# An LSTM step's input projection, made in column tiles directly in the step's PSUM bank

**Trace summary.** How to read it: one execution, slowest core, us unless ns; L and a number is a source line. 1 busy time by engine, 2 the same in 40 slices (tenths; PEclk the granted TensorE clock), 3 DMA queues, 4 the chain that set the end, 5 groups by cost and what they waited for, 6 DMA issues and landing times.

```text
span 765.3 us, 21434 instructions
## 1 busy us (share of the span) xinstructions
PE 721.9 (94%) x7974; PEld 321.6 (42%) x7974; DVE 483.9 (63%) x1466; ACT 320.8 (42%) x724; POOL 75.8 (10%) x138
## 2 busy tenths in 40 slices
PE   1659999999999999999999999999999999999985
PEld 0224444444444444444444444444444444444432
DVE  7996665656666666656665666566666666665543
ACT  1863443444344344443434343443434343433332
POOL 1000010101010100101010101010101011010101
PEclk9989999999999999999999999999999999999999
DMA  8932333333333333333333333333333333323220
GB/s 288 219 77 70 91 83 81 76 79 86 88 91 85 82 76 78 79 93 82 93 82 78 78 77 85 89 89 89 79 79 78 78 92 82 96 71 79 66 51 15
DMA packets 69508, 67.55 MB, mean 88 GB/s; under 512 B 15185, under 2 KB 47953, under 8 KB 68465
## 3 DMA queue, kind: packets, MB, share of 16 engines
q1 hardware_dynamic: 69490, 67.31, 35.8%
HBM read 25.24 MB, written 8.39 MB: 44 GB/s over the span
## 4 chain that ended last, share of the span: by engine, by line
PE 89%; DVE 6%; issue 4%; ACT 1%; DMA 0%; SPq 0%; POOL 0%; POOLq 0%; DVEq 0%
PE gates L619 45%; PE xp L636 43%; PE trp L659 2%; DVE wh_part L436 1%; DVE w_max L402 1%; ACT if_act L349 0%; DVE xw L494 0%; DMA h_in<-in_cond_dram 0%; DVE hT L522 0%; ACT tc L356 0%; DVE x_max L458 0%; DVE c L512 0%; DVE h_part L518 0%; DVE fc L506 0%; DVE x_part L470 0%
## 5 line engine op out<-in xcount | busy, mean ns | idle before, releaser
L636 PE MATMUL xp<-wx_part,xT 128*128 128x512 f16 x1536 | 358.2, 384 | 10.4 <-DVE xw L494 8.3
L619 PE MATMUL gates<-wh_part,hT 128*32 128x512 f16 x6144 | 355.0, 380 | 6.2 <-DVE hT L522 5.2
L636 PEld LDWEIGHTS xp<-wx_part,xT 128*128 128x128 f16 x1536 | 141.3, 99 | 218.6 <-issue 67.4
L619 PEld LDWEIGHTS gates<-wh_part,hT 128*32 128x32 f16 x6144 | 152.4, 96 | 162.5 <-DVE hT L522 9.5
L349 ACT ACTIVATE if_act<-gates,gate_unscale 128x256 f32<-128x256 f32 x128 | 60.6, 473 | 311.1 <-PE gates L619 308.3
L506 DVE TENSOR_TENSOR fc<-if_act,c 128x128 f32<-128x128 f32 x128 | 37.4, 292 | 192.4 <-ACT if_act L349 192.4
L292 POOL TENSOR_TENSOR out_buf<-h,x_res 128x128 f32<-128x128 f32 x128 | 71.6, 559 | 649.2 <-DVE h L526 649.2
L341 ACT ACTIVATE gates<-seeds,seed_scale 128x512 f32<-128x512 f32 x127 | 86.1, 678 | 34.5 <-DMA seeds<-xw 34.5
L494 DVE SCALAR_TENSOR_TENSOR xw<-xp,xw_scale,bias_all 128x512 f32<-128x512 f32 x128 | 92.0, 720 | 7.2 <-DVE xw_scale L486 7.1
L518 DVE SCALAR_TENSOR_TENSOR h_part<-tc,o_act 128x128 f16<-128x128 f32 x127 | 37.0, 291 | 47.7 <-ACT tc L356 47.7
L356 ACT ACTIVATE tc<-c 128x128 f32<-128x128 f32 x128 | 39.6, 309 | 54.5 <-DVE c L512 54.5
(11 more groups left out here) (52 smaller groups left out, 188.9 us busy)
## 6 DMA issues: line engine op xcount, KB each, us to landing
seeds<-xw SPq DMA_DIRECT2D x512, 64.0 KB, 2.0
x_in<-in_x_dram SPq DMA_DIRECT2D x128, 64.0 KB, 1.9
x_res<-in_x_dram SPq DMA_DIRECT2D x128, 64.0 KB, 2.0
out_dram<-out_buf SPq DMA_DIRECT2D x128, 64.0 KB, 1.7
wx_raw<-in_L_cond_Wx_dram SPq DMA_DIRECT2D x4, 1024.0 KB, 8.7
wh_raw<-in_L_cond_Wh_dram SPq DMA_DIRECT2D x16, 256.0 KB, 17.5
h_in<-in_cond_dram SPq DMA_DIRECT2D x1, 64.0 KB, 1.9
h_units<-h_part SPq DMA_DIRECT2D x4, 16.0 KB, 11.6
```

Source lines behind the costliest of these rows:

```text
L619: last = nc.tensor.matmul(bank[Q * j:Q * j + Q, :], hT[:, half, a, m, :], wh_part[:, w, m, j, :], start=start and (a, w, m) == (HI, HI, 0) ...
L636: last = nc.tensor.matmul(xp[j % 2][:, :], xT[:, n % 2, a, k, :], wx_part[:, w, k, j, :], start=(a, w, k) == (HI, HI, 0), stop=(a, w, k) = ...
```

**Starting point.**

| What | Before |
|---|---|
| Median time | 766.72 us |
| Span of the profiled execution | 765.3 us |
| PE busy | 721.9 us, 94% of the span |
| DVE busy | 483.9 us, 63% |
| ACT busy | 320.8 us, 42% |
| Chain that ended last: PE, DVE, issue | 89%, 6%, 4% |
| Recurrent matmuls (6144) | 355.0 us busy |
| x product matmuls (1536) | 358.2 us busy |
| Transposes on PE (256) | 35.3 us busy |

**Reference program.**

```python
xW = einsum('ntd,dg->ntg', x, Wx) + b
def step(carry, xw_t):
    prev_h, prev_c = carry
    a = xw_t + prev_h @ Wh
    i = sigmoid(a[:, :H]); f = sigmoid(a[:, H:2*H])
    o = sigmoid(a[:, 2*H:3*H]); g = tanh(a[:, 3*H:])
    next_c = f * prev_c + i * g
    next_h = o * tanh(next_c)
    return (next_h, next_c), next_h
c0 = zeros
out = x + all next_h, in the order of the 128 steps
```

**Patch.** x is loaded in chunks of eight steps in the layout (unit group, batch), as h has it. VectorE takes the chunk's maximum, transposes it in 32 x 32 blocks, and ScalarE and VectorE split it. TensorE then makes the projection of a step with the recurrent product's form, 48 matmuls into four column tiles, and writes it into the gate bank of that step, seven steps ahead, on top of a bias that ScalarE has put there eight steps ahead. The transposes on TensorE, the evictions of the x product, and the moves of seeds are gone. All eight PSUM banks are gate banks. At the start seven steps are projected before the first recurrent product, and VectorE rescales their banks ("fix") once the scale of h is known. In the last 16 steps the nine projections that remain are spread out; the filler matmuls are gone.

```diff
+            def seed(i, s):
...
+                    act.wait_ge(o_ready, HALVES * (step_of(i, s) - CH + 1))
+                    act.activation(banks(s), bias_units[:, :, :], ACT.Copy,
+                                   scale=seed_scale[:, k % 2:k % 2 + 1]).then_inc(seeded, 1)
...
-                if not isinstance(i, int) or RING * i + s + 2 < T:
-                    seed(i, s + 2)
-                if s % TB == 1:
-                    take_turned(i, s // TB + AHEAD_TURN)
+                seed(i, s + CH)
+                if r in (4, 5):
+                    x_hi(i, k + 2, r - 4)
...
+            def x_turn_half(i, k, half):
...
+                    piece = nc.vector.transpose(
+                        x_turn[:, HB * half:HB * half + HB, :, :].rearrange("p t m b -> p (t m b)"),
+                        x_raw[:, k % 2, HB * half:HB * half + HB, :].rearrange("p t c -> p (t c)"))
...
+            def fix(s):
+                dve.wait_ge(x_done, max(s + 1, AHEAD))
+                nc.vector.scalar_tensor_tensor(
+                    out=banks(s), in0=banks(s), scalar=first_ratio[:, :], in1=bias_first[:, :, :],
+                    op0=ALU.mult, op1=ALU.add).then_inc(fixed, 1)
...
-                take_product(i, *divmod(s + AHEAD_PRODUCT, J))
-                if r == 0:
-                    x_hi(i, n + AHEAD_SPLIT)
-                if r == 1:
-                    x_lo(i, n + AHEAD_SPLIT)
-                if r == 3:
-                    x_scales(i, n + AHEAD_SPLIT + 1)
+                if known(i) and now < CH - 2:
+                    fix(now + 2)
+                if known(i) and now < 2:
+                    x_lo(0, 1, now)
+                if r < 2:
+                    x_max_half(i, k + 2, r)
+                if r == 1:
+                    step_scales(i, k + 1)
+                if r in (2, 3):
+                    x_turn_half(i, k + 2, r - 2)
+                if r == 3:
+                    x_scales(i, k + 2)
+                if r in (5, 6):
+                    x_lo(i, k + 2, r - 5)
...
+            fix(0)
+            fix(1)
+            for half in range(2):
+                x_turn_half(0, 1, half)
+            x_scales(0, 1)
+            for m in range(M):
+                weight_lo(wh_raw, wh_part, wh_scale, m, wh_hi_ready, wh_lo_ready)
...
+            def x_product(s, f, a, b, m):
+                for j in range(J):
+                    to = bank(s, f)[Q * j:Q * j + Q, :]
+                    last = nc.tensor.matmul(
+                        to, x_part[:, s // CH % 2, a, s % CH, m, :], moving(wx_part, b, m, j, f),
+                        start=False, stop=False, skip_group_check=True)
+                return last
...
+            def x_half(i, s, f):
...
+                if f == 0 and (not known(i) or now >= CH):
+                    pe.wait_ge(seeded, now - CH + 1)
+                if f == 0 and r % HB == 0:
+                    pe.wait_ge(x_lo_ready, 2 * chunk_of(i, k) + r // HB + 1)
+                for a, b in ((HI, HI), (HI, LO), (LO, HI)):
+                    for m in range(M):
+                        last = x_product(s, f, a, b, m)
...
             def step(i, s):
...
-                pe.wait_ge(hT_hi_ready, nxt + 1)
-                recurrent(gates[(s + 1) % BANKS], (s + 1) % 2, False,
-                          lambda: pe.wait_ge(hT_lo_ready, nxt + 1)).then_inc(gates_done, 1)
+                if not (known(i) and step_of(i, s) == 0):
+                    recurrent(i, s)
+                for f in range(HALVES):
+                    x_half(i, s + AHEAD, f)
```

More of the change, by code:

```diff
@@ L28 @@
 Q = 32
[L29 to L38, removed]
+M = 4
+CH = 8
+BODY = 2 * CH
+HALVES = 1
+BANKS = 8
+AHEAD = 7
+HI, LO = 0, 1
+MID = 7
+TOP = 14
+TINY = 2.0 ** -40
 ONE_EXP = 1 << 23
+EXP_BITS = 0x7F800000
 SUM_SHRINK = 14
-WARM = 7
-HI, LO = 0, 1
 OUT_FREE = 16
 H_FREE = 2
-PRODUCTS = ((HI, HI), (HI, LO), (LO, HI))
 def lstm_kernel(nc: bass.Bass, x: bass.AP, h0: bass.AP, wx: bass.AP, wh: bass.AP, bias: bass.AP,
@@ L131, in lstm_kernel @@
         hT = sb("hT", [P, 2, 2, M, B], F16)
[L132 to L143, removed]
+        x_res = sb("x_res", [P, 2, CH, P], F32)
@@ L144, in lstm_kernel @@
+        out_buf = sb("out_buf", [P, 2, CH, P], F32)
+        zeros = sb("zeros", [P, GC], F16)
+        gates = ctx.enter_context(nc.psum_tensor("gates", [P, BANKS, GC], F32))
+        wx_in = [sem(f"wx_in{m}") for m in range(M)]
+        wh_in = [sem(f"wh_in{m}") for m in range(M)]
         h0_loaded = sem("h0_loaded")
-        h0_moved = sem("h0_moved")
-        x_in_loaded = [sem(f"x_in_loaded{n}") for n in range(2)]
+        bias_loaded = sem("bias_loaded")
+        x_raw_loaded = [sem(f"x_raw_loaded{n}") for n in range(2)]
@@ L189, in lstm_kernel, with bank, banks @@
         f32v = lambda t: t.bitcast(F32)
-        has = lambda i, n: not isinstance(i, int) or 0 <= 2 * i + n < NBLK
-        block_of = lambda i, n: 2 * i + n
-        uses = lambda i, n: i + n // 2 + 1
+        i32v = lambda t: t.bitcast(I32)
+        known = lambda i: isinstance(i, int)
+        step_of = lambda i, s: BODY * i + s
+        chunk_of = lambda i, k: 2 * i + k
+        has_chunk = lambda i, k: not known(i) or chunk_of(i, k) < NCH
+        has_step = lambda i, s: not known(i) or step_of(i, s) < T
+        def bank(s, f):
+            slot = (s // ROUND) % HALVES
+            return gates[:, (s % ROUND) * HALVES + f, HC * slot:HC * slot + HC]
+        def banks(s):
+            slot = (s // ROUND) % HALVES
+            first = (s % ROUND) * HALVES
+            return gates[:, first:first + HALVES, HC * slot:HC * slot + HC]
         block = ctx.enter_context(nc.Block())
@@ L214, in move_seeds, with load_x @@
[L214 to L235, removed]
+            def load_x(i, k):
+                for j in range(J):
+                    sp.dma_start(x_raw[Q * j:Q * j + Q, k % 2, :, :],
+                                 x_units[chunk_of(i, k), j, :, :, :]).then_inc(x_raw_loaded[k % 2], 16)
@@ new lines, in load_residual, with load_weights, chunk_dmas @@
+            def load_residual(i, k):
+                for j in range(J):
+                    sp.dma_start(x_res[Q * j:Q * j + Q, k % 2, :, :],
+                                 x_units[chunk_of(i, k), j, :, :, :]).then_inc(x_res_loaded[k % 2], 16)
+            def load_weights(raw, rows, m, signal):
+                for j in range(J):
+                    sp.dma_start(raw[Q * j:Q * j + Q, m, :], rows[m, j, :, :]).then_inc(signal[m], 16)
+            def chunk_dmas(i, k):
+                if has_chunk(i, k + 4):
+                    sp.wait_ge(x_turned, chunk_of(i, k) + 3)
+                    load_x(i, k + 4)
+                parts = 2 if known(i) and chunk_of(i, k) == NCH - 1 else 1
+                for r in range(parts):
+                    a, b = CH * r // parts, CH * (r + 1) // parts
+                    sp.wait_ge(out_ready, H_FREE + CH * chunk_of(i, k) + b)
+                    for j in range(J):
+                        sp.dma_start(out_units[chunk_of(i, k), j, :, a:b, :],
+                                     out_buf[Q * j:Q * j + Q, k % 2, a:b, :]).then_inc(out_stored[k % 2], 16)
+                if has_chunk(i, k + 2):
+                    load_residual(i, k + 2)
@@ L237, in _ @@
             for n in range(2):
                 sp.sem_inc(out_stored[n], OUT_FREE)
+            load_weights(wx_raw, wx_rows, 0, wx_in)
+            load_weights(wx_raw, wx_rows, 1, wx_in)
             load_x(0, 0)
[L240 to L243, removed]
@@ L244, in _ @@
[L244 to L255 removed]
+            load_weights(wx_raw, wx_rows, 2, wx_in)
@@ new lines, in step @@
+            def step(i, s):
+                u, k, r = s % 2, s // CH, s % CH
+                now = step_of(i, s)
+                back = f32v(unscale[:, k % 2:k % 2 + 1])
+                for f in range(HALVES):
+                    act.wait_ge(gates_done, HALVES * now + f + 1)
+                    if r == 0 and f == 0:
+                        act.wait_ge(step_scales_ready, chunk_of(i, k) + 1)
+                    act.activation(if_act[:, u, f, :, :].rearrange("p a c -> p (a c)"),
+                                   bank(s, f)[:, 0:2 * CW], ACT.Sigmoid, scale=back).then_inc(if_ready, 1)
+                    act.activation(g_act[:, u, f, :], bank(s, f)[:, 3 * CW:4 * CW], ACT.Tanh,
+                                   scale=back).then_inc(g_ready, 1)
+                    act.activation(o_act[:, u, f, :], bank(s, f)[:, 2 * CW:3 * CW], ACT.Sigmoid,
+                                   scale=back).then_inc(o_ready, 1)
+                    act.wait_ge(c_ready, HALVES * now + f + 1)
+                    act.activation(tc[:, u, f, :], c[:, u, f, :], ACT.Tanh).then_inc(tc_ready, 1)
+                seed(i, s + CH)
+                if r in (4, 5):
+                    x_hi(i, k + 2, r - 4)
@@ L373, in _ @@
+            act.wait_ge(wh_scale_ready, 1)
+            for m in range(M):
+                weight_hi(wh_raw, wh_part, wh_scale, m, wh_hi_ready)
+            for half in range(2):
```

(227 more changed lines are left out.)

623 lines of the change are left out of this document (279 added, 344 removed).

**Outcome.** Run time went up by 5.5%.

The kernel after takes 809.31 us (median of four runs, 807.27 to 810.92), the kernel before 766.75 us beside it: a ratio of 1.055, 95% interval 1.053 to 1.057. The change makes the kernel 5.5% slower.

The account below looks back on a forecast made before the run. TensorE was taken to set the pace, at 5.40 us a step instead of 5.51, just above the chain's 5.28. Sum: 766.7 - 13 (about 120 steps) + 3.5 (start) = 757 us, range 750 to 766.

Parts of the forecast that it names:

- the step time of the steady loop times 120: Steady loop: the step falls from 5.51 to 5.40 us, which over about 120 steps is 13 us.
- A step of 5.40 us instead of 5.51, paced by TensorE: Steady loop: without transposes TensorE needs 2.70 us for each of two products, 5.40 us, still above the chain's 5.28 us.
- 13 us foreseen for 120: Steady loop: gain of 13 us over about 120 steps from the step going from 5.51 to 5.40 us.
- the recurrence's own chain, foreseen at 5.28 us: Last steps without an x product: the chain through ScalarE and VectorE takes 5.28 us, 0.12 us below TensorE's step.
- the x product in column tiles runs like the recurrent one: Steady loop: 48 matmuls in four column tiles take the recurrent product's measured 2.70 us.
- VectorE's new work fits into its pauses: Steady loop: block maxima, transposes and splits, some 1 to 2 us in most steps of a chunk, fit VectorE's pause.
- the way to a slower kernel that was named, steps of 5.6 us: Steady loop: VectorE delays the next multiply or column tiles run slower, giving about 778 us; slower in all 0.14.
- The 3.5 us charged for the start: Start: gates read at about the same time, but TensorE idles and comes back slow; 3.5 us lost.

**Why the prediction was wrong.**

The prediction was 757 us, and the kernel took 809.3 us. The step that failed is the sum's silence on the seam between two passes of TensorE's loop: it took the step time of the steady loop times 120 and let the passes join without a gap, as they did before. What the runs showed in its place:

- **The main cause is the jump back of TensorE's loop, whose body no longer stays at hand.** The change lengthens that body from 992 matmuls and weight loads to 3072, by taking 16 steps into a pass instead of 8 and by giving the x product 48 matmuls instead of 12. With that loop written out as straight code and nothing else changed, the kernel took 765.2 us, 44.1 us less and more than the whole loss of 42.6 us; by the traces, 41.4 us of it stand in the five steps with a jump. The kernel before, given bodies of 1984 and 2976 such instructions, paused at each of its six and three jumps too, and took 789.1 and 777.8 us; with 992 it fetches 12 packets of code in all, a jump takes 0.21 us, and no pass pauses. The two lengths could have been counted from the diff; that 3072 is too long, nothing before the change showed.

- **Why a jump was so dear here.** After the jump TensorE stands still for about 6 us, and the first product behind it then takes 4.0 to 5.3 us instead of 2.77, at a granted clock of 0.50 to 0.70. The jump itself takes 4.0 to 4.3 us; then one instruction of the body runs, and the next waits 3.3 to 4.0 us more, until a second packet of code is there. With the loop begun four steps later, the jump took 3.8 to 4.3 us, the second wait was gone, the pause was 2.4 to 2.9 us, and a step with a jump lost 3.1 us instead of 8.3. The chunk's output and the next residual are moved in the pauses of after and not in those of the shifted loop, but the packets of code take as long with them (0.9 to 1.4 us) as without (1.1 to 1.3 us). That the jump's target lies at the end of a packet is the likely reason for the second wait; it was not tried by itself.

- **A step of 5.40 us instead of 5.51, paced by TensorE, was right in direction and too small, and its mechanism was half wrong.** The steps went to 5.34 us, and 101 steps of the steady loop gained 15.8 us, against 13 us foreseen for 120. But TensorE does not pace them any more: its weight loads wait 0.47 us for the transposed h, which is ready at 235.94 us, and the next recurrent product starts at 236.00; before the change h was ready at 404.92 us and TensorE came to it at 405.21. The pace is the recurrence's own chain, foreseen at 5.28 us. In it the multiply that makes h's upper part takes 357 ns instead of 291, which is as much as the chain grew; its scale is now read from memory and no longer a constant, and that this is why was not tried. Timeline of the kernel after:

```profile
235.63 0.31 DVE L490 STREAM_TRANSPOSE hT<-h_part 128x128 f16<-128x128 f16 x1
...
236.00 2.28 PEld L624 LDWEIGHTS gates<-wh_part,hT 128*32 128x32 f16 x48 [0.47 <-DVE hT L490]
236.00 2.77 PE L624 MATMUL gates<-wh_part,hT 128*32 128x512 f16 x48
```

- **That the x product in column tiles runs like the recurrent one was right:** 382 ns a matmul beside 384 ns once the loop is written out. That VectorE's new work fits into its pauses was right but for some tenths of a us in single steps, so the way to a slower kernel that was named, steps of 5.6 us, did not happen.

- **The 3.5 us charged for the start were too little.** The first gates are read 8.4 us later (69.44 instead of 61.05 us), and the next eight steps cost another 2.4 us. VectorE got to the last piece of Wh at 45.34 us instead of 37.45, after a wait for its load in both kernels: the loads moved 200 GB/s in the first 20 us where they had moved 286. The prediction ordered the work on VectorE and left the loads out. Wx now comes in 256 KB pieces of 32 partitions, as Wh did before and does still, and no longer in 1024 KB pieces of 128. That is the likely reason: in the kernel before, 428 GB/s were moved from 8.75 to 13.75 us, while Wx came, and 213 from 20 to 40 us. It was not tried.

- **The sum had no term for the end, and the last 13 steps lost 7.8 us.** The filler products are gone, TensorE idles 2.65 us in a step without an x product, and in five of the six places behind such a step the next product took 4.1 to 4.5 us instead of 2.8, at a granted clock of 0.60 to 0.65 around it. With the loop written out it happened at two of the same six places, and this part lost 3.1 us.

With the jumps away, the gain of the steady loop and these losses nearly cancel: 765.2 us is 0.25% under the kernel before (ratio 0.9975, interval 0.9961 to 0.9989).

**What to carry to other kernels.**

Count the instructions that a loop's body puts on each engine before lengthening it: a step that is 3% faster does not pay for a body that must be fetched again on every pass, and the bill comes once for each jump: 3.6 to 3.7 us with bodies of 1984 and 2976 matmuls and weight loads. If a long body can't be avoided, write it out. If a jump is dearer than that, look at the first instructions behind it: a second wait just after the first instruction went away here when the body began four steps later. A queue of instructions in the profile whose packets grow from 12 to 111, with waits put down to "issue" at even distances, is the sign.

**What the runs showed of the hardware.**

TensorE's jump back costs next to nothing with 992 matmuls and weight loads in the body (13 jumps before, 0.21 to 0.23 us each, none with a pause) and stops the engine with 1984, 2976 and 3072. The Trainium skill, page "Runtime: NRT & Kernel Launch", section "Instruction fetch mechanics", says that a taken jump whose target lies outside the current window of two pages has to wait until that page is fetched. The pauses, each with a packet of code that lands 1.4 to 1.8 us before its end, agree; the kernel before, whose body is longer than two packets of 256 and which does not pause, does not. The same section of the Trainium skill gives TensorE an instruction memory of 128 KiB, 2048 instructions. The runs do not settle that figure: a pass with 1984 matmuls and weight loads is 2032 recorded instructions, which fills eight packets of 256 almost wholly and touches nine unless it starts near the first place of one. The blocks of 16 KiB in which the section of the Trainium skill lets the memory be refilled agree with the 1.57 MB in 96 packets of the written-out loop.

A jump to code that has to be fetched takes 3.35 to 4.35 us on TensorE's queue: 3.84 to 4.26 us with 0 to 17 GB/s in the pause, 3.98 to 4.35 us with 138 to 146. The engine's idle time is shorter, 2.1 to 2.9 us, since it first works off what is queued: 24 matmuls begin after the jump has begun, at the first jump of the kernel after. Where a second packet is awaited just behind the jump, it is 5.9 to 6.5 us.

Straight code of 192 matmuls and weight loads in 5.34 us was supplied without such a pause over 96 steps, six passes' worth.
